# Prefix of an attention and mixture-of-experts layer: transposes in bf16, gates by token, attention with keys and values as the stationary operand

**Profile.** How to read it: one execution, slowest core, us unless ns; L and a number is a source line. 1 busy time by engine, 2 the same in 40 slices (tenths; PEclk the granted TensorE clock), 3 DMA queues, 4 the chain that set the end, 5 groups by cost and what they waited for, 6 DMA issues and landing times.

```text
span 5087.4 us, 64394 instructions; the slowest of 8 cores (4951.3 to 5087.4 us)
## 1 busy us (share of the span) xinstructions
PE 3554.8 (70%) x28371; PEld 2478.8 (49%) x28486; DVE 1096.7 (22%) x2089; ACT 849.3 (17%) x1289; POOL 1111.7 (22%) x1337
## 2 busy tenths in 40 slices
PE   3756878777878775565766656667566675677888
PEld 2654656554656552354545455445454455533333
DVE  3242222222222222111111111211112111113222
ACT  6301222311132220011111111111111111100000
POOL 0001000010000012125243252432524334221010
PEclk7556767677767677887888878888888888889989
DMA  5211101012010115993967939679395894986452
GB/s 161 79 63 26 26 14 26 14 26 34 14 26 14 26 20 124 169 166 64 169 111 127 168 67 172 110 135 172 68 169 106 137 171 76 168 207 170 95 141 78
DMA packets 221237, 497.44 MB, mean 98 GB/s; under 512 B 85850, under 2 KB 94426, under 8 KB 211744
## 3 DMA queue, kind: packets, MB, share of 16 engines
q0 software_dynamic: 210112, 434.21, 48.8%
q1 hardware_dynamic: 10848, 59.11, 3.2%
HBM read 1056.81 MB, written 117.44 MB: 231 GB/s over the span
## 4 chain that ended last, share of the span: by engine, by line
PE 42%; DMA 34%; DVE 6%; issue 6%; ACT 6%; another core or an unknown queue 4%; POOL 2%; SPq 0%; DVEq 0%; POOLq 0%; ACTq 0%
DMA w<-w13h 14%; DMA y_rows<-ysb,ysi 11%; PE SA L671 5%; DMA yg<-y_rows,sl 5%; PE SB L678 4%; PE SA L587 3%; PE SB L587 2%; PE SA L694 2%; DMA w13o<-w13h,o 2%; PE SA L595 2%; PE SB L595 2%; ACT pt L1164 2%; PE SA L549 2%; PE SA L553 2%
## 5 line engine op out<-in xcount | busy, mean ns | idle before, releaser
L671 PE MATMUL SA<-xT,w 128*128 128x0 bf16 x2816 | 419.5, 313 | 356.1 <-DMA w<-w13h 323.7
L671 PEld LDWEIGHTS SA<-xT,w 128*128 128x128 bf16 x2816 | 302.1, 111 | 445.4 <-DMA w<-w13h 349.4
L433 POOL DMA_INDIRECT y_rows<-ysb,ysi x368 | 363.2, 987 | 600.8 <-DVE ysb L1053 540.1
L694 PE MATMUL SA<-w2s,hT 128*128 128x0 bf16 x1408 | 313.5, 380 | 219.5 <-DVE ysb L1053 207.0
L1045 DVE TENSOR_TENSOR hT<-SB,silu 128x512 bf16<-128x512 f32 x253 | 175.1, 692 | 1257.3 <-PE SB L678 1186.2
L1164 ACT ACTIVATE pt<-SA 128x2048 bf16<-128x2048 f32 (+3 forms) x128 | 199.4, 1558 | 1041.6 <-PE SA L555 1041.6
L678 PE MATMUL SB<-xT,w 128*128 128x0 bf16 x2816 | 365.0, 286 | 0.3 <-issue 0.3
L1200 ACT ACTIVATE silu<-SA 128x512 f32<-128x512 f32 x253 | 151.3, 598 | 1188.1 <-PE SA L671 1133.9
L358 POOL DMA_DIRECT2D w<-w13h x198 | 142.4, 720 | 876.8 <-PE SB L678 830.8
L678 PEld LDWEIGHTS SB<-xT,w 128*128 128x128 bf16 x2816 | 292.8, 104 | 50.8 <-issue 0.5
L694 PEld LDWEIGHTS SA<-w2s,hT 128*128 128x128 bf16 x1408 | 132.5, 108 | 358.1 <-DVE ysb L1053 213.9
(11 more groups left out here) (276 smaller groups left out, 5509.5 us busy)
## 6 DMA issues: line engine op xcount, KB each, us to landing
w<-w13h POOLq DMA_DIRECT2D x198, 1024.0 KB
w2s<-w2h POOLq DMA_DIRECT2D x72, 1408.0 KB
pnl<-wqkv_p POOLq DMA_DIRECT2D x96, 256.0 KB, 8.1
tritp<-trit SPq DMA_DIRECT2D x32, 512.0 KB, 4.5
acc<-x_all SPq DMA_DIRECT2D x8, 1024.0 KB, 18.9
tritp<-x_all SPq DMA_DIRECT2D x8, 1024.0 KB, 4.8
pnl<-woT POOLq DMA_DIRECT2D x64, 128.0 KB, 5.3
base<-acc SPq DMA_DIRECT2D x8, 1024.0 KB, 12.4
```

The costliest lines, as they stand in the source:

```text
L433: e.indirect_dma_start(y4_d[:], bass.IndirectOffsetOnAxis(ap=ysi[:, col:col + 1], axis=0), ysb[u % 4][:], None, bounds_check=topys, oob_is ...
L671: mm = e.matmul(h1b[n % 2].shape_from_register(shp[0]), wt[:, c * 128:(c + 1) * 128], xT[:, c * CAP:(c + 1) * CAP].shape_from_register(shp ...
L694: mm = e.matmul(yb[u % 2].shape_from_register(shp[1 + t]), hT[:, i * CAP + t * 128:i * CAP + (t + 1) * 128], wt[:, i * 512:(i + 1) * 512]. ...
```

**Timings so far.**

| | us |
|---|---|
| median of 3 runs | 5134.44 (5115.62 to 5181.48) |
| the profiled execution's own time | 5089.14 |
| its span on the slowest core (core 1) | 5087.4 |
| spans of all cores | 4951.3 to 5087.4 |
| TensorE busy | 3554.8 (70%) |
| TensorE weight loads busy | 2478.8 (49%) |
| VectorE / ScalarE / GpSimd busy | 1096.7 / 849.3 / 1111.7 |
| mean granted clock of TensorE, core 1 | 0.794 of full speed |

**Reference program.**

```python
xn = layernorm(x)                                  # D = 2048, 2048 tokens
q, k, v = xn @ Wq.T, xn @ Wk.T, xn @ Wv.T          # 32 heads of 64
logf = log_sigmoid(xn @ Wf.T + bf)                 # one forget gate per head
c = cumsum(logf, axis=1)
scores = q k^T / 8 + c_i - c_j, causal             # softmax over j
attn = softmax(scores) @ v @ Wo.T
# experts on the same xn: softmax gates, 2 of 4 groups, top 4 of 16 experts,
# silu(x W1) * (x W3) @ W2 each, plus 2 shared experts on every token
out = x + attn + moe(xn)
```

**Change tried.** The diff replaces everything ahead of the experts.

- Norm: `bn_stats` in place of sums and squares, the normalised tile in bf16, transposes of bf16 tiles, eight to a PSUM bank, emptied by ScalarE and VectorE in halves; six buffers for x.
- Gates: forget gates and router logits come from one matmul with a tile of tokens as weights and 48 columns. The cumulative sum is three accumulating matmuls per tile with constant 128x128 matrices, and running sums of pairs of tiles on VectorE. Its three bf16 parts go to DRAM and back as rows.
- Attention: a step is a block of 128 keys against up to 1024 queries (12 steps per head); the probabilities are already keys by queries, the values are the weights, and the output arrives as features by queries, with a copy of the sums of the exps on 64 partitions. A reciprocal and a multiply over 1024 columns per head end it. There is no transpose back.
- Between the steps of pair p stand the projections of pair p+1, in pieces of 8 matmuls (`HALVES_AT`), except for pairs 0 and 15; pairs 0 and 1 are projected before.
- One output projection at the end, 16 matmuls of 512 columns per group. x is loaded again through two buffers, added to and stored as `base`.
- `PRE = []`: the experts' loads stay on GpSimd's queue as before.

```diff
-QT_ORDER = [(h, qt) for h in range(2) for qt in (7, 0, 6, 1, 5, 2, 4, 3)]
+STEPS = [(j, kind) for j in range(4) for kind in ("other", "own")] + [(j, "both") for j in range(4, 8)]
+NS = len(STEPS)
+HALVES_AT = [2, 1, 1, 1, 0, 1, 1, 0, 1, 1, 0, 1]
...
# TensorE
+        for k in range(20):
+            proj(0, k)
+        e.wait_ge(v_pp, 1)
+        for half in range(2):
+            for j in range(8):
+                tt, mate = half * 8 + j, (1 - half) * 8 + j
+                o = sa4[tt // 4][0:H, (tt % 4) * 128:(tt % 4 + 1) * 128]
+                e.matmul(o, nlt[:, tt * H:(tt + 1) * H], tri4[:, 0:128], start=True, stop=False)
+                e.matmul(o, pps[:, j * H:(j + 1) * H], tri4[:, 128:256], start=False, stop=False)
+                mm = e.matmul(o, nlt[:, mate * H:(mate + 1) * H], tri4[:, 256 + half * 128:384 + half * 128],
+                              start=False, stop=True)
             mm.then_inc(p_cum, 1)
+        for k in range(20):
+            proj(1, k)
...
+        def av(n):
...
+            e.wait_ge(a_exp, n + 1)
...
+            if n % NS == 0 and n:
+                e.wait_ge(v_nrm, n // NS)
+            q0, w = j * 128, NQ - j * 128
...
+                    vt = va[:, t * 192 + h * 64:t * 192 + h * 64 + 128]
...
+        qk(0)
+        for n in range(NT):
+            p = n // (2 * NS)
+            if n + 1 < NT:
+                qk(n + 1)
+            if 0 < p < NPAIR - 1:
+                for k in halves_of(n % (2 * NS)):
+                    proj(p + 1, k)
+            av(n)
+        e.wait_ge(v_nrm, 2 * NPAIR)
+        for n in range(32):
+            qt, dq = divmod(n, 4)
+            if qt == 0:
+                e.wait_ge(d_wo[dq], 16)
+            if n >= 4:
+                e.wait_ge(v_wo, n - 3)
+            for pc in range(16):
+                mm = e.matmul(sa4[n % 4], afm[:, pc * NQ + qt * 128:pc * NQ + (qt + 1) * 128],
+                              wot[dq][:, pc * 512:(pc + 1) * 512], start=(pc == 0), stop=(pc == 15))
+            mm.then_inc(p_wo, 1)
...
# VectorE
+        def normalize(p, h):
+            k = 2 * p + h
+            e.wait_ge(p_av, NS * (k + 1))
+            vs, ss = slice(h * 64, h * 64 + 64), slice(64 - h * 64, 128 - h * 64)
+            e.reciprocal(rc[vs, :], avp[ss, :]).then_inc(v_li, 1)
+            e.wait_ge(v_li, k + 1)
+            e.tensor_tensor(afm[vs, p * NQ:(p + 1) * NQ], avp[vs, :], rc[vs, :], op=OP.mult).then_inc(v_nrm, 1)
...
# ScalarE
+        for n in range(NPAIR * 2 * NS):
+            a, b = live(n)
+            base = (n % 2) * 1024
+            e.wait_ge(p_qk, n + 1)
+            if n >= 3:
+                e.wait_ge(p_av, n - 2)
+            e.activation(pt[n % 3][:, 0:b - a], SA[:, base + a:base + b], AF.Exp).then_inc(a_exp, 1)
...
# SyncE's queue, after the pairs
         for tt in range(8):
             if tt >= 2:
+                e.wait_ge(d_base[tt % 2], 16 * (tt // 2))
+            e.dma_start(xw[tt % 2][:], x_d[(8 + tt) * 128:(9 + tt) * 128, :]).then_inc(d_xw[tt % 2], 16)
+            if tt >= 1:
+                e.wait_ge(v_wo, 4 * tt)
+                e.dma_start(base_d[(tt - 1) * 128:tt * 128, :], xw[(tt - 1) % 2][:]).then_inc(
+                    d_base[(tt - 1) % 2], 16)
```

More of the change, by code:

```diff
@@ L118, in build_program @@
[L118 to L124, removed]
@@ L143, in build_program, with sb1 @@
[L143 to L146, removed]
-    s1.close()
+    def sb1(name, shape, dt):
+        return s1.enter_context(nc.sbuf_tensor(name, shape, dt))
+    kaug = [[sb1(f"kaug{b}{i}", [68, NKV], BF16) for i in range(2)] for b in range(2)]
+    vaug = [sb1(f"vaug{b}", [128, 16 * 192], BF16) for b in range(2)]
@@ new lines, in build_program @@
+    qaug = [[sb1(f"qaug{b}{i}", [68, NQ], BF16) for i in range(2)] for b in range(2)]
+    pt = [sb1(f"pt{i}", [128, 1024], BF16) for i in range(3)]
+    xnt = sb1("xn_oth", [128, ND * NQ], BF16)
+    pnl = sb1("pnl", [128, 3 * 2048], BF16)
+    trium = sb1("trium_s", [128, 128], BF16)
+    odiag = sb1("odiag_s", [128, 128], BF16)
+    wfg = sb1("wfg_s", [128, 16 * 48], BF16)
+    bfr = sb1("bfr", [128, H], F32)
+    stt = sb1("stt", [128, 16 * 24], F32)
+    mv = sb1("mv", [128, 16 * 4], F32)
@@ new lines, in build_program, with sbp, sbr @@
+    tri4 = sb1("tri4_s", [128, 512], F32)
+    selb = sb1("selb", [128, 272], BF16)
+    cf = sb1("cf_s", [128, NCF], F32)
+    tris = sb1("tris_s", [128, 256], BF16)
+    sP = contextlib.ExitStack()
+    def sbp(name, shape, dt):
+        return sP.enter_context(nc.sbuf_tensor(name, shape, dt))
+    xf = [sbp(f"xf{i}", [128, D], F32) for i in range(6)]
+    xnb = [sbp(f"xnb{i}", [128, D], BF16) for i in range(4)]
+    sP.close()
+    sR = contextlib.ExitStack()
+    def sbr(name, shape, dt):
+        return sR.enter_context(nc.sbuf_tensor(name, shape, dt))
@@ new lines, in build_program @@
+    rg = sbr("rg", [128, 3600], F32)
+    rk1 = sbr("rk1", [128, 2048], F32)
+    rk2 = sbr("rk2", [128, 2048], F32)
+    rh = sbr("rh", [128, 128 * 24], BF16)
+    ohl = [sbr(f"ohl{i}", [128, 1024], BF16) for i in range(2)]
+    nlt = sbr("nlt", [128, 512], F32)
+    pps = sbr("pps", [128, 512], F32)
+    chi = sbr("chi", [H, NKV], BF16)
+    cmid = sbr("cmid", [H, NKV], BF16)
+    clo = sbr("clo", [H, NKV], BF16)
+    negm = sbr("negm", [H, NQ], BF16)
+    sR.close()
+    afm = sb1("afm", [128, NPAIR * NQ], BF16)
@@ L230, in of_kind, with w13_sem, w2_sem @@
         return sum(1 for k, _ in ITS[:it] if k == ITS[it][0])
+    def w13_sem(n):
+        pre = n // NI in PRE
+        uses = sum(1 for k in range(n % 4, n + 1, 4) if (k // NI in PRE) == pre)
+        return (d_w13b if pre else d_w13)[n % 4], 16 * uses
+    def w2_sem(m):
+        pre = m // 4 in PRE
+        uses = sum(1 for k in range(m % 3, m + 1, 3) if (k // 4 in PRE) == pre)
+        return (d_w2b if pre else d_w2)[m % 3], 16 * uses
     def w13_at(it, i):
@@ new lines, in sync_program @@
+        for tt in range(6):
+            load_x(tt)
+        for dst, src in ((identb, identb_d), (trium, trium_d), (odiag, odiag_d), (tri4, tri4_d), (bfr, bf_d),
+                         (tris, tris_d), (cf, cf_d)):
+            e.dma_start(dst[:], src[:]).then_inc(d_const, 16)
+        for b in range(2):
+            for i in range(2):
+                e.dma_start(kaug[b][i][67:68, :], ones_d[0:1, :]).then_inc(d_ones, 16)
+                e.dma_start(qaug[b][i][64:67, :], ones_d[0:3, 0:NQ]).then_inc(d_ones, 16)
@@ new lines, in sync_program @@
+        for tt in range(6, 16):
+            load_x(tt)
+            if tt >= 9:
+                e.wait_ge(a_xn, tt)
+                e.dma_start(xnd_d[(tt - 9) * 128:(tt - 8) * 128, :], xnb[(tt - 1) % 4][:]).then_inc(
+                    d_xnd[(tt - 1) % 4], 16)
+        e.wait_ge(a_xn, 16)
+        e.dma_start(xnd_d[896:1024, :], xnb[3][:]).then_inc(d_xnd[3], 16)
+        e.wait_ge(a_sp, 2)
+        e.dma_start(c3_d[:, 0, :], chi[:]).then_inc(d_c3, 16)
+        e.wait_ge(v_sp, 3)
+        e.dma_start(nm_d[:], negm[:]).then_inc(d_c3, 16)
@@ new lines, in sync_program @@
+        e.wait_ge(a_sp, 4)
+        e.dma_start(c3_d[:, 1, :], cmid[:]).then_inc(d_c3, 16)
+        e.wait_ge(a_sp, 6)
+        e.dma_start(c3_d[:, 2, :], clo[:]).then_inc(d_c3, 16)
+        e.wait_ge(d_c3, 64)
+        for p in range(NPAIR):
+            if p >= 2:
+                e.wait_ge(p_av, 24 * (p - 1))
+            for i in range(2):
+                h = 2 * p + i
+                e.dma_start(kaug[p % 2][i][64:67, :], c3_d[h]).then_inc(d_crow[p % 2], 16)
+                e.dma_start(qaug[p % 2][i][67:68, :], nm_d[h:h + 1, :]).then_inc(d_crow[p % 2], 16)
@@ L250, in sync_program @@
+        e.wait_ge(p_av, 24 * NPAIR)
+        e.wait_ge(p_pj, 10 * NPAIR)
         for tt in range(8):
             if tt >= 2:
[L252 to L263, removed]
@@ new lines, in sync_program @@
+        for n in range(4):
+            load13(n)
+        e.wait_ge(p_wo, 32)
+        e.wait_ge(d_base[0], 64)
+        e.wait_ge(d_base[1], 64)
+        for m in range(3):
+            load2(m)
+        for ex in range(NE):
+            it = it_of[ex]
+            for i in range(NI):
+                n = ex * NI + i + 4
+                if n // NI in PRE:
+                    e.wait_ge(p_h3, it * NI + i + 1)
+                    load13(n)
+            for q in range(4):
+                m = ex * 4 + q + 3
+                if m // 4 in PRE:
+                    e.wait_ge(p_yu, (it * 4 + q + 1) * 4)
+                    load2(m)
@@ new lines, in gpsimd_program, with third @@
+        e.memset(epst[:], 1e-5).then_inc(g_one, 1)
+        e.dma_start(wfg[:], wfg_d[:]).then_inc(d_wfg, 16)
+        def third(j, p):
+            for s2 in range(2):
+                e.dma_start(pnl[:, j * 2048 + s2 * 1024:j * 2048 + (s2 + 1) * 1024],
+                            wqkv_d[j * 16 + p][:, s2 * 1024:(s2 + 1) * 1024]).then_inc(d_p[j], 16)
+        for j in range(3):
+            third(j, 0)
+        for b in range(2):
```

(210 more changed lines are left out.)

684 lines of the change are left out of this document (206 added, 478 removed).

**Outcome.** The edit saved 10.8% of the run time.

The kernel takes 4599.20 us (median of 3 runs, 4579.63 to 4740.71) against 5134.44 us: 535 us less, a ratio of 0.8922 with an interval of 0.8776 to 0.9069. The run of 4740.71 us is left out of the ratio, as four of its cores had a granted clock of 0.75 to 0.76 where they had 0.86 to 0.88 in the run of 4599.20 us. The profiled execution of each, on core 1 the slowest both times, went from 5087.4 to 4597.4 us, 490 us less.

What follows compares the result with a forecast made beforehand. The part ahead of the experts was taken to set the gain: 266 + 878 + 155 + 57 = about 1356 us against 2006, 650 us less, or 4485 us; forecast 4500 us, range 4380 to 4680.

Steps and rivals of the forecast that it cites:

- What the part ahead of the experts loses the whole kernel should lose: Whole kernel: the experts' part, some 3080 us, stays untouched, so the 650 us saved ahead of it shorten the total.
- The front, 266 us until attention begins: Kernel start to attention: 115 us of norm, 2x38 of projections, 25, and 50 of routing, 266 us in all.
- the norm, forecast at 115 us: Layer norm at the kernel's start: bound by loading the 16 MB of x, about 115 us against 168 before.
- The rest of the front, forecast at 151 us: Between norm and attention: two 38 us projections over gate and router vector work, 25 us, then 50 us of routing.
- 58 us per pair: Attention: 34 us of projections, 17 us of attention and short waits, for each of 14 pairs; 878 us for all sixteen.
- the 33 forecast for the first pair: Attention: each of the two pairs without projections inside takes 33 us.
- the short waits: End of each head in attention: only short waits, included in the 58 us of a pair.
- a slow reciprocal as a smaller risk: End of each head: a reciprocal of 1024 columns could cost 5 us per head, 160 us in all; no chance given.
- Exp hidden at about 20 us a pair: Attention: the exps, 18,432 columns at about 0.83 ns and 24 starts, take 20 us and are hidden.
- The output projection paced by its two buffers, 155 us: Behind attention: 110 us of matmul, paced by two x buffers in turn and the last two weight loads, 155 us.
- The hand-over to the experts: From the output projection's end to the experts' first loads: stays 57 us.
- The way to a slower kernel: Attention waits on normalising and exp, TensorE at 1.2 GHz, 105 us a pair, time near 5200 us; slower given 0.01.

**Why the prediction was right in its direction and range, and where its terms missed.**

**The cause of the 535 us.** The change shortens only the part ahead of the experts, by 544 us on the slowest core (2006 to 1462 us). Half of it, 268 us, comes from attention: a step of 128 keys against up to 1024 queries uses matmuls of up to 512 columns and leaves the output in the layout that the output projection reads. The kernel before had 128-column and 65-column matmuls, a transpose per 128 queries and waits of 0.5 to 1.7 us on it, and its attention matmuls ran at 1.2 GHz (mean granted clock over eight pairs 0.72, after the change 0.90). With the projections put back behind the pair and the reciprocal replaced by a copy, a pair took 60.2 us, of which 35 us are projections; so the new attention is 25 us where the old one was 48. What of these 23 us belongs to the wider matmuls, to the missing transposes and to the clock was not isolated. With the projections alone put back behind the pair, a pair took 70.7 us, still 15.6 us under the 86.3 us of before: the form of attention, not the interleaving of projections with attention, made the gain. Interleaving added 2.4 us a pair.

**The front** gave 198 us. 94 us of them are the cumulative sum's 256 fp32 matmuls and the triangle's loads: the kernel before with 1/16 of both reached its first projections 94 us sooner and took 5032 us against 5122. Doing two pairs' projections ahead of and beside the routing is worth 16 us, by the run that put them behind it. The remaining 88 us were not isolated; by the trace, but not shown by a run, they are the transposes and turns of the gates, the logits that now come from the gates' matmul, the tables behind the routing (attention no longer waits for them), and the first weights, already there.

**The output projection and the hand-over** gave 78 us: one stage of 113 us with TensorE busy for 112 of it in place of two of 92 and 77 us, and one last store of 4 us before the experts in place of eight at once.

Point by point:

- *What the part ahead of the experts loses the whole kernel should lose:* right within what can be told: that part lost 544 us, the medians 535 us, the two profiled executions 490 us. The untouched experts' part differs by up to 59 us from run to run.
- *The front, 266 us until attention begins:* it was 287 us. The term that was mis-sized is the norm, forecast at 115 us and measured at 168. I took it as bound by 16 MB of x. It was bound by the order of SyncE's queue: each late load stood behind a store that waited for an earlier tile. With those stores on GpSimd's queue the late tiles came every 5.9 us in place of 12.6 to 13.1, the norm ended at 123 us and the kernel took 4556 us; ScalarE, busy for 67.3 of 68 us, then set the pace. The rest of the front, forecast at 151 us (two pairs' projections, 25 us and half the routing), took 119 us and won back 32 us of the norm's 53.
- *58 us per pair, that is 51 us of matmuls at full clock and 7 us left for short waits at the heads' ends:* it was 68.3 us, and 42 us against the 33 forecast for the first pair, without projections inside it; attention and projections took 1037 us and not 878. (The 86 us of a pair before, from which the saving was counted, are right, though the 691 us they come from hold eight pairs and not the seven that were written.) The step that failed is the short waits: the reciprocal of 1024 columns takes 6.55 us, and with the multiply VectorE holds the accumulator for 7.8 us, while TensorE has only 3.6 us of projections to do. The prediction named a slow reciprocal as a smaller risk, at 5 us per head or 160 us in all, and left it out of its sum. The 5 us of wait were right; the price was 240 us (by so much sooner did the output projection begin with a copy in place of the reciprocal), as about 5 us of matmuls behind each wait also ran at 1.2 GHz. With a copy of equal size instead, the pair took 52.6 us, TensorE was busy without a gap at full clock and the kernel took 4322 us. So the matmuls were sized well, 52.6 us against 51, and the waits were not: 15.7 us a pair with what they cost in clock, against 7.
- *Exp hidden at about 20 us a pair:* right; ScalarE was busy for 19 us a pair, and TensorE's only waits within thirteen pairs are those on the division.
- *The output projection paced by its two buffers, 155 us:* wrong, it was 113 us. A store of 1 MB took 4.0 us and a load 5.6 us to land, against 13.8 us of matmul per tile. I had priced them from stages where eight such transfers were queued at once (12.4 and 18.9 us). The hand-over to the experts, taken to stay at 57 us, was 25 us: 10 of the 32 us were never there, as TensorE's last matmul before ends at 1959 us and not at 1949, and the other 22 went because one store is left, not eight.
- *The way to a slower kernel, waits on normalising and exp with TensorE at 1.2 GHz throughout, 105 us a pair:* the waits on normalising came and cost 15.7 us a pair with their clock, but TensorE got back to 2.4 GHz each time within some 5 us, and the pair stayed at 68.3 us.

The sum was 106 us short at the experts' start (1356 against 1462 us): 159 us too little for the pairs and 21 for the front, 74 too much behind them. That these errors went against each other is luck: without the 74 us the sum would have given about 4411 us in place of 4485, 188 us under the measured time, and near the lower end of the range.

The Trainium skill, "VectorE: DVE Perf Modes", section "First, the fixed hardware budget", says that the reciprocal runs as an iterative divide with a repeat count of 8. The trace agrees that it is far from a plain operation: 6552 ns against 1219 ns for a copy of the same 64x1024 tile, 5.4 times. No run here shows the count itself.

**What to carry to other kernels.**

When one operation releases an accumulator that the next stage needs, price it by its own row or by a run with a copy in its place, and put at least as much independent work of TensorE in front of the wait: here 3.6 us stood against 7.8 us, and the wait cost half as much again in clock as in time. Read a queue's issue order as a dependency: a store that waits for a late tile delays every load behind it, here with six buffers for the loads. Take a time to landing from a stage like the one you forecast: 1 MB landed in 4.0 and 5.6 us where one or two such transfers were under way, and in 12.4 and 18.9 us where eight were queued at once. No run here separated the number of transfers from what else the stages moved.

**What the runs showed of the hardware that was not expected.**

- RECIPROCAL on VectorE, 64x1024 fp32 from PSUM: 6552 ns, 6.4 ns per column; a copy 1219 ns, a multiply 1222 ns.
- Each gap of 4.7 or 5.2 us on TensorE was followed by about 5 us of matmuls at 1.2 GHz (512 columns at 428 ns) before 2.4 GHz (215 ns) came back, on all 26 heads of the thirteen pairs; with no gap the granted clock stayed at 1.00 over 611 us.
- A load of ScalarE's function table took 1.28 us; two per tile of the norm are 2.6 of the 5.9 us that a tile takes once the loads of x no longer wait.
- The experts' part, the same instructions in every run, lasted 3065 to 3124 us. A change of less than 1% of this kernel is read from its stage, not from the total.
